# Expert routing rewritten in a mixture, Mamba, mixture kernel: per-block choices, 16-bit one-hots, and split expert weights kept in device memory

## The chip, the cores and the metric

The kernel runs on one core of a Trainium2 chip. The metric is the device time of one execution in microseconds (us), lower being better. A change of less than 0.3% can't be told from none by the measurement of this kernel.

## What is computed

```python
x = L0_attn_hidden_states                                  # (2, 1024, 512) float32
x = x + 0.5 * ffn(layernorm(x), gate_w, expert_w, expert_b)
x = x + attn(layernorm(x), ...)                            # a Mamba block, untouched by the change
x = x + 0.5 * ffn(layernorm(x), gate_w, expert_w, expert_b)   # the same weights again

def ffn(x, gate_w, expert_w, expert_b):    # 2048 tokens, D = 512, 8 experts, top 2
    logits = einsum('td,ed->te', xf, gate_w)
    top_w, top_i = top_k(logits, 2)
    top_w = softmax(top_w)
    gates = zeros((T, 8)).at[arange(T)[:, None], top_i].set(top_w)
    y = einsum('td,edo->eto', xf, expert_w) + expert_b[:, None, :]
    return einsum('te,eto->to', gates, y)
```

## The kernel before

The program has three blocks: the first mixture (`mixes[0]`), the Mamba block, and the second mixture (`mixes[1]`). All three are written engine by engine, with semaphores by hand; each engine's order is the order of its code, and nothing starts in a block before the one ahead of it has ended. Both mixtures are built by the same five functions (`mix_sync` for SyncE's queue, `mix_tensor`, `mix_scalar`, `mix_vector`, `mix_pool`) and run through the same stages:

1. Norm and logits. 16 tiles of 128 tokens, in 4 blocks (`NQ`) of 4 (`QT`). VectorE takes the statistics (L341) and writes the normed tile (L358); GpSimd does the inverse root (L363); TensorE turns the tile (L377), ScalarE copies it out (L522), TensorE multiplies two tiles at a time with the gate weights (L427, result 8 x 256), ScalarE copies that (L508) and TensorE turns it back (L435). SyncE's queue stores the normed tiles to `xn_rows` (L394).
2. Weights. The 8 experts' weights are loaded (L384, 1 MB each), rounded to the high part (`w_hi`, ScalarE, L515), and the low part is the difference (`w_lo`, L545): experts 2, 3 and 4 on GpSimd, the other five on VectorE. Both mixtures do it, from the same inputs.
3. Routing. VectorE takes the two best experts of each token (L590, L593), makes one-hots (L599), TensorE ranks (L456, L457), VectorE makes from ranks and bounds a slot for each choice (L611 to L641), and then a table that says which token fills each slot: one-hots of the slot's tile and of its place in the tile (L644, L648, and L559 on GpSimd), multiplied by TensorE (L463), copied at L656. `emap` (L651 to L654) is the expert of each slot tile.
4. Slot loop. 39 slot tiles of 128 slots, three buffers each (`U = 3`). GpSimd gathers the tile's tokens (L567), TensorE turns them (L473), ScalarE and VectorE make high and low part (L540, L673), TensorE does 12 products (L482), VectorE adds the bias (L681) and SyncE's queue stores the tile to `slots_out` (L399). `result` waits until the store that last used its buffer has landed (`m.y_out[u]`), and stands on VectorE between the low parts of the tiles that follow.
5. Pick. GpSimd gathers each token's two results (L703), VectorE adds them (L709, L716).

Of the kernel before, what the change touches and what calls it, by code (L numbers as in the profile page):

```python
# [20 lines left out]
P = 128  # L21
# [19 lines left out]
PAIR = 2  # L41
# [66 lines left out]
def build(nc, hidden, w_in, b_in, conv_w, conv_b, a_log, d_param, dt_bias, norm_w, w_out, b_out,  # L108
          mup, gate_w, expert_w, expert_b, out):
    ctx = ExitStack()  # L110
    with ctx:
# [9 lines left out]
        slots_out = nc.dram_tensor("slots_out", [MAX_SLOT_TILES * P, D], F32)  # L121
        a_rows = nc.dram_tensor("a_rows", [NT, NH * P], F32)
# [19 lines left out]
        iota_p = sb("iota_p", [P, P])  # L142
        token_id = sb("token_id", [P, NT])
# [14 lines left out]

        s_dve, s_pool = sem("dve_step"), sem("pool_step")
# [12 lines left out]
        class Norm:  # L172
# [30 lines left out]
        both_gate_taken, both_logits_done, both_best_ready, both_gate_exp = (  # L203
            sem("mix_gate_taken"), sem("mix_logits_done"), sem("mix_best_ready"), sem("mix_gate_exp"))
        both_sent_ready, both_ranks_done, both_map_ready, both_parts_ready = (
            sem("mix_sent_ready"), sem("mix_ranks_done"), sem("mix_map_ready"), sem("mix_parts_ready"))
        both_tile_ready, both_low_ready, both_high_ready, both_w_hi_made = (
            sem("mix_tile_ready"), sem("mix_low_ready"), sem("mix_high_ready"), sem("mix_w_hi_made"))
# [5 lines left out]
        class Mix:  # L214


            def __init__(self, n, turn):
# [7 lines left out]
                self.gate_taken = both_gate_taken  # L225
                self.logits_done = both_logits_done
# [5 lines left out]
                self.parts_ready = both_parts_ready  # L232
                self.tile_ready = both_tile_ready
# [17 lines left out]
            def allocate(self, stack):  # L251
# [11 lines left out]
                self.logits_T = [self.eb[0:NE, (NQ + q) * BLK:(NQ + q + 1) * BLK] for q in range(NQ)]  # L263
                self.slot_part_i = sb("slot_part_i", [P, 2, 2, NT], U32)
                self.slot_part = sb("slot_part", [P, 2, 2, NT])
                self.table = sb("table", [P, MAX_SLOT_TILES], U32)
                self.zeros = sb("zeros", [P, NT])
                self.lt = sb("lt", [P, P])
                self.total = sb("total", [P, 4, NE])
# [14 lines left out]

                with ExitStack() as early:
                    self.hot_low = sb("hot_low", [P, 2 * NT, P], F16, early)
                    self.hot_tile = sb("hot_tile", [P, 2 * NT, MAX_SLOT_TILES], F32, early)
                    self.hot_high = sb("hot_high", [P, 2 * NT, MAX_SLOT_TILES], F16, early)
                    hot_words = NT * P + 3 * NT * MAX_SLOT_TILES
                    sb("to_xt", [P, 2 * QT * D - hot_words], F32, early)  # L290
# [4 lines left out]
                    self.one_hot = sb("one_hot", [P, 2, NT, NE], F32, early)  # L295
                    self.sent = sb("sent", [P, NT, NE], F32, early)
                    self.rank = sb("rank", [P, NT, NE], F32, early)
                    self.counts = sb("counts", [P, NE, NT], F32, early)
                    self.offsets = sb("offsets", [P, NE, NT], F32, early)
# [80 lines left out]

        turn_banks, out_banks = [banks[0], banks[1], banks[7]], [banks[4], banks[5], banks[6]]
# [4 lines left out]

        def mix_sync(sp, m, last):
            nm = m.norm

            for q in range(NQ):  # L390
                for e in {0: (0,), 2: (1, 2, 3)}.get(q, ()):
                    load_expert(sp, m, e)
# [8 lines left out]
            for e in range(4, NE):  # L401
                load_expert(sp, m, e)
            sp.wait_ge(m.logits_done, m.at(1, 1))
            if m is mixes[0]:
                sp.wait_ge(params_T, 1)
# [12 lines left out]
        def mix_tensor(pe, m, after_logits=None):  # L418
            nm = m.norm

            def gate(h):

                pe.wait_ge(nm.xt_ready, nm.at(NT, (h + 1) * PAIR))
                if h >= 2:
                    pe.wait_ge(m.gate_taken, m.at(NT // PAIR, h - 1))
# [5 lines left out]
            def gate_turn(h):  # L431

                pe.wait_ge(m.gate_taken, m.at(NT // PAIR, h + 1))
                for t in range(h * PAIR, (h + 1) * PAIR):
                    last = nc.tensor.transpose(banks[6][:, t * NE:(t + 1) * NE], m.logits_T[t // QT][:, (t % QT) * P:(t % QT + 1) * P],  # L435
                                               ident[0:NE, 0:NE])
                return last
# [3 lines left out]
            for h in range(NT // PAIR):  # L441
# [4 lines left out]
                if h >= 2:  # L446
                    gate_turn(h - 2)
            gate_turn(NT // PAIR - 2)
            gate(NT // PAIR - 1)
            gate_turn(NT // PAIR - 1).then_inc(m.logits_done, 1)  # L450
            if after_logits:
                after_logits()

            pe.wait_ge(m.sent_ready, m.at(1, 1))
            flat = m.sent[:, :, :].rearrange("p t e -> p (t e)")
            nc.tensor.matmul(banks[3][:, 0:P], m.lt[:], flat, start=True, stop=True)  # L456
            nc.tensor.matmul(banks[3][:, P:2 * P], ones[:], flat, start=True, stop=True).then_inc(m.ranks_done, 1)  # L457

# [34 lines left out]
            pe.wait_ge(m.w_lo_made, m.at(NE, NE))  # L493
# [10 lines left out]
        def mix_scalar(act, m):  # L504
            nm = m.norm
            def take_gate(h):
                act.wait_ge(nm.xt_used, nm.at(NT // PAIR, h + 1))
                nc.scalar.copy(m.logits_T[h * PAIR // QT][:, h * PAIR % QT * P:(h * PAIR % QT + PAIR) * P],  # L508
                               banks[4 + h % 2][0:NE, 0:PAIR * P]).then_inc(m.gate_taken, 1)

# [6 lines left out]
            for h in range(NT // PAIR):  # L517
                for t in range(h * PAIR, (h + 1) * PAIR):
# [5 lines left out]
                    if t >= 2 * QT:  # L524
                        w_hi(t // QT - 2, [t % QT])
                if h:
                    take_gate(h - 1)
            take_gate(NT // PAIR - 1)
            for e in (2, 3):
                w_hi(e)  # L530
# [3 lines left out]
            for e in range(4, NE):  # L534
                w_hi(e)
# [11 lines left out]
        def mix_pool(pool, m):  # L547
            def pool_low(e):
                pool.wait_ge(m.w_hi_made, m.at(KD * NE, KD * (e + 1)))
                w_low(nc.gpsimd, m, e).then_inc(m.w_lo_made, 1)  # L550
# [5 lines left out]
            for j in range(2):  # L556
                hot = m.hot_high[:, j * NT:(j + 1) * NT, :]
# [12 lines left out]
        def mix_vector(dve, st, m, block_ready, after_norm=None, after_table=None):  # L570
# [86 lines left out]
            if after_table:  # L657
                after_table()
# [1229 lines left out]
```

## Time and profile before

| | |
|---|---|
| median of 3 runs | 1507.93 us (1505.29 to 1510.36) |
| profiled execution, its own time | 1507.64 us |
| its span, first to last instruction | 1505.8 us |
| TensorE busy | 1215.1 us, 81% |
| VectorE busy | 1076.5 us, 71% |
| mean granted TensorE clock | 0.902 |
| first mixture up to its first product | 0 to 84.7 us |
| second mixture up to its first product | 1243.4 to 1319.5 us |

Times in rows are microseconds from the span's start. PE is TensorE (PEld its weight loads), DVE VectorE, ACT ScalarE, POOL GpSimd, SP SyncE; a q behind a name is the engine's own sequencer or queue. A granted clock of 1.00 is 2.4 GHz and of 0.50 is 1.2 GHz. The profiled execution is 0.3 us from the median.

### The profile page before, as it was taken

The numbers are of one execution on the slowest core, as the hardware profiler recorded it, in microseconds if no ns is written. First come the engines' busy times: TensorE is split into PE (matmuls) and PEld (weight loads), VectorE is DVE, ScalarE is ACT, GpSimd is POOL, SyncE is SP. The second block draws the span as 40 slices with busy tenths as digits, with TensorE's granted clock in tenths as the row PEclk, the third lists the DMA queues.
The fourth block names the chain that finished last, engine by engine and source line by source line (L and its number), as shares of the span: only waits on it lengthen the run. The fifth ranks groups of instructions, "written<-read, shape, count | busy, mean of one in ns | idle before, by whom it ended". The sixth has DMA issues, their size and how long they took to land. (4 is left out here: it accounts for less than half of the span.)

```text
span 1505.8 us, 26560 instructions
## 1 busy us (share of the span) xinstructions
PE 1215.1 (81%) x7525; PEld 917.6 (61%) x7526; DVE 1076.5 (71%) x1635; ACT 544.5 (36%) x1227; POOL 409.3 (27%) x422
## 2 busy tenths in 40 slices
PE   6289960686689999999999999999999976199940
PEld 3168850565567767767677777676776744178830
DVE  5943337887578878888788888798787847933334
ACT  4311110367434444444344444444444415211100
POOL 1542227610112112121212121221222111632335
PEclk9689995798889999999999999999999978599975
DMA  9445546134623233223233332333232207355548
GB/s 330 176 121 165 155 131 190 42 133 164 190 76 103 82 94 92 81 77 115 78 90 90 82 111 71 92 88 101 66 113 59 59 0 274 132 146 160 161 133 264
DMA packets 113216, 183.99 MB, mean 122 GB/s; under 512 B 14094, under 2 KB 41338, under 8 KB 112918
## 3 DMA queue, kind: packets, MB, share of 16 engines
q1 hardware_dynamic: 101536, 146.14, 30.7%
q0 software_dynamic: 11360, 37.23, 9.8%
q8 instruction: 21, 0.34, 0.1%
q14 instruction: 21, 0.17, 0.0%
q10 hardware_dynamic: 278, 0.10, 0.0%
HBM read 137.28 MB, written 46.14 MB: 122 GB/s over the span
## 5 line engine op out<-in xcount | busy, mean ns | idle before, releaser
L1214 ACT ACTIVATE x_tok<-bank,dt_tok 128x64 f32<-128x64 f32 x512 | 118.7, 314 | 456.6 <-PE bank L1040 456.6
L1029 PE MATMUL bank<-xn_hi,w_hi 128*128 128x512 f32 x512 | 216.4, 423 | 12.8 <-DVE w_lo L1258 12.8
L1091 PE MATMUL bank<-wo_hi,y_both 128*128 128x512 f32 x512 | 203.4, 439 | 2.5 <-DVE xres L1335 2.5
L1029 PE MATMUL bank<-xn_lo,w_hi 128*128 128x512 f32 x512 | 202.7, 396 | 0.0
L1029 PE MATMUL bank<-xn_hi,w_lo 128*128 128x512 f32 x512 | 202.4, 395 | 0.0
L1384 POOL TENSOR_TENSOR b_dec<-b_tok,wts 128x128 f32<-128x128 f32 x128 | 57.2, 447 | 492.8 <-DVE wts L1298 492.8
L681 DVE TENSOR_TENSOR mix_y_sb<-bank,mix_eb 128x512 f32<-128x512 f32 x78 | 53.9, 692 | 160.2 <-PE bank L482 153.1
L1335 DVE SCALAR_TENSOR_TENSOR xres<-bank,rs_grp,xres 128x512 f32<-128x512 f32 x128 | 95.8, 748 | 85.7 <-PE bank L1091 78.4
L1298 DVE TENSOR_TENSOR_SCAN wts<-a_flat,ident 128x512 f32<-128x512 f32 x128 | 156.4, 1222 | 0.6 <-DMA a_flat<-a_rows 0.6
L1276 DVE SCALAR_TENSOR_TENSOR x_c<-x_raw,par,x_c 128x512 f32<-128x512 f32 x192 | 145.6, 759 | 11.0 <-DVE x_c L1276 4.3
L540 ACT CAST mix_xg_T_hi<-bank 128x512 fp32r<-128x512 f32 x78 | 45.7, 587 | 261.2 <-PE bank L473 261.2
L1308 DVE TENSOR_TENSOR wts<-wts,g_in 128x512 f32<-128x512 f32 x128 | 135.0, 1055 | 3.3 <-POOL b_dec L1384 2.3
L482 PE MATMUL bank<-mix_w_hi,mix_xg_T_hi 128*128 x312 | 131.9, 423 | 0.5 <-issue 0.5
L567 POOL DMA_INDIRECT mix_xg<-xn_rows,mix_table x78 | 80.6, 1033 | 175.9 <-PE bank L473 164.9
L482 PE MATMUL bank<-mix_w_hi,mix_xg_T_lo 128*128 x312 | 124.6, 399 | 0.0
L482 PE MATMUL bank<-mix_w_lo,mix_xg_T_hi 128*128 x312 | 124.6, 399 | 0.0
L1029 PEld LDWEIGHTS bank<-xn_hi,w_hi 128*128 128x128 f32 x512 | 97.5, 190 | 41.6 <-DVE w_lo L1258 13.2
L1091 PEld LDWEIGHTS bank<-wo_hi,y_both 128*128 128x128 f32 x512 | 102.4, 200 | 23.8 <-DVE xres L1335 4.7
L1029 PEld LDWEIGHTS bank<-xn_hi,w_lo 128*128 128x128 f32 x512 | 97.4, 190 | 21.8
L1029 PEld LDWEIGHTS bank<-xn_lo,w_hi 128*128 128x128 f32 x512 | 97.8, 191 | 16.8
L1091 PE MATMUL bank<-wo_lo,y_both 128*128 128x512 f32 x256 | 105.9, 414 | 0.0
L1063 PE MATMUL bank<-wts,x_tok 128*64 128x128 f32 x1024 | 86.2, 290 | 2.1 <-issue 1.2
(234 smaller groups left out, 2249.5 us busy)
## 6 DMA issues: line engine op xcount, KB each, us to landing
a_flat<-a_rows SPq DMA_DIRECT2D x128, 256.0 KB, 3.3
slots_out<-mix_y_sb SPq DMA_DIRECT2D x78, 256.0 KB, 3.3
mix_w_raw<-in_L_ffn_expert_w_dram SPq DMA_DIRECT2D x16, 1024.0 KB, 13.9
w_raw<-in_L_attn_W_in_dram SPq DMA_DIRECT2D x36, 256.0 KB, 2.9
xn_rows<-mix_xn SPq DMA_DIRECT2D x8, 1024.0 KB, 8.5
g_rows<-g_stage SPq DMA_DIRECT2D x16, 512.0 KB, 2.8
g_in<-g_rows SPq DMA_DIRECT2D x32, 256.0 KB, 2.7
c_ring<-c_rows SPq DMA_DIRECT2D x128, 64.0 KB, 2.2
```

Of the source, the lines that this page charges most:

```text
L482: last = nc.tensor.matmul(out_banks[u][:], m.xg_T[px][:, u, k, :], m.w[pw][:, ds(e * KD + k * D, D)], start=(k == 0 and n == 0), stop=(k = ...
L567: nc.gpsimd.indirect_dma_start(m.xg[:, n % U, :], None, xn_rows[:, :], bass.IndirectOffsetOnAxis(m.table[:, n:n + 1], 0)).then_inc(m.xg_in ...
L681: nc.vector.tensor_tensor(m.y_sb[:, u, :], out_banks[u][:], m.eb[:, ds(e, D)], ALU.add).then_inc(m.y_ready, 1)
L1029: last = nc.tensor.matmul(banks[i % 2][:], w_grp[pw][:, i, k, :], xn[px][:, k, b.tb * BLK:(b.tb + 1) * BLK], start=(k == 0 and n == 0), st ...
L1063: last = nc.tensor.matmul(banks[5 + j][h * HD:(h + 1) * HD, t], x_tok[:, c % 2, hh * HD:(hh + 1) * HD], wts[:, c, hh * P:(hh + 1) * P], st ...
L1091: last = nc.tensor.matmul(banks[7][:], y_part[py][:, j, i * P:(i + 1) * P], wo[pw][:, j, :], start=(j == 0 and n == 0), stop=(j == CT - 1 ...
L1214: last = nc.scalar.activation(x_tok[:, c % 2, h * HD:(h + 1) * HD], banks[2 + c % 2][:, h * HD:(h + 1) * HD], ACT.Copy, scale=dt_tok[:, ds ...
L1276: ins = nc.vector.scalar_tensor_tensor(dst, src[:, k:k + BLK], w[k], dst, ALU.mult, ALU.add)
L1298: nc.vector.tensor_tensor_scan(wts[:, c, :], a_rep[:, c, :], ident4[:], 0.0, ALU.mult, ALU.add).then_inc(scan_done, 1)
L1308: nc.vector.tensor_tensor(w, w, g_in[:, b.par, c * P:(c + 1) * P][:, None, :].to_broadcast([P, GH, P]), ALU.mult).then_inc(wts_ready, 1)
L1335: nc.vector.scalar_tensor_tensor(row, banks[7][:], rs_grp[:, b.par, i:i + 1], row, ALU.mult, ALU.add).then_inc(out_added, 1)
L1384: nc.gpsimd.tensor_tensor(b_dec[:, c % 2, :].rearrange("p (h n) -> p h n", h=GH), b_tok[:, b.par, c * NS:(c + 1) * NS][:, None, :].to_broa ...
```

## The change

- The gate product has the token tile as the stationary operand: 4 products of 128 x 8 a tile, into a bank for each block of 4 tiles (`gate_banks`). The copies L508 and the turns L435 are gone, and `PAIR` is 1.
- The choice of experts, its one-hots and their sum are made for each block of tokens, in a loop over `q`; in the first mixture a low part of expert `q` stands behind each of the first three blocks.
- `sent`, the running sum `cum`, `iota16`, `token16` and the one-hots of the table are 16-bit. The ranks come from a scan and three products; the eight scans over `counts` (L623) are gone, and `emap` is one comparison and one reduction in place of eight instructions.
- GpSimd no longer makes low parts or `hot_high`; VectorE does.
- The first mixture stores both parts of all experts to device memory (`keep_experts`, 16 stores of 1 MB on SyncE's queue, ahead of the slot loop's stores). The second mixture neither loads nor splits the weights: GpSimd fetches both parts (`fetch_expert`, 16 loads of 1 MB).

```diff
+        def fetch_expert(pool, m, e):
+            for p in range(2):
+                pool.dma_start(m.w[p][:, e * KD * D:(e + 1) * KD * D], w_parts[p][e * P:(e + 1) * P, :]).then_inc(w_back[e // 2], 16)
+
+        def keep_experts(sp, m):
+            sp.wait_ge(m.w_lo_made, NE)
+            for e in range(NE):
+                for p in range(2):
+                    sp.dma_start(w_parts[p][e * P:(e + 1) * P, :], m.w[p][:, e * KD * D:(e + 1) * KD * D].bitcast(F32)).then_inc(w_kept, 16)
...
-                for e in {0: (0,), 2: (1, 2, 3)}.get(q, ()):
+                for e in {0: (0, 1), 1: (2,), 2: (3, 4)}.get(q, ()) if m is mixes[0] else ():
...
+            if m is mixes[0]:
+                keep_experts(sp, m)
             with sp.Fori(0, SLOT_LOOPS) as i:
...
-                for k in range(KD):
-                    last = nc.tensor.matmul(banks[4 + h % 2][0:NE, 0:PAIR * P], gw_T[:, k, :], m.xt[:, h % 2, k, :],
-                                            start=(k == 0), stop=(k == KD - 1))
+                for t in range(h * PAIR, (h + 1) * PAIR):
+                    for k in range(KD):
+                        last = nc.tensor.matmul(gate_banks[t // QT][:, t % QT * NE:(t % QT + 1) * NE], m.xt[:, h % 2, k, t % PAIR * P:(t % PAIR + 1) * P],
+                                                gw_T[:, k, :], start=(k == 0), stop=(k == KD - 1))
...
+            nc.tensor.matmul(banks[3][:, P:P + NE], ones16[:], m.cum[:, :, NT - 1], start=True, stop=True)
+            nc.tensor.matmul(banks[3][:, 0:P], earlier16[:], sent, start=True, stop=False)
+            nc.tensor.matmul(banks[3][:, 0:P], ones16[:], cum, start=False, stop=True).then_inc(m.ranks_done, 1)
...
+            if m is mixes[0]:
+                pe.wait_ge(m.w_lo_made, NE)
+            else:
+                for n in range(NE // 2):
+                    pe.wait_ge(w_back[n], 64)
...
             for q in range(NQ):
                 norm_rstd(pool, m.norm, q)
-            pool_low(2)
-            pool_low(3)
...
+                if m is mixes[1]:
+                    fetch_expert(pool, m, 2 * q)
+                    fetch_expert(pool, m, 2 * q + 1)
...
+            for q in range(NQ):
+                tok = slice(q * QT, (q + 1) * QT)
+                dve.wait_ge(nm.xt_used, nm.at(NT // PAIR, (q + 1) * QT // PAIR))
...
+                if m is mixes[0] and q < NQ - 1:
+                    low_part(q)
...
+            tile = m.slot_part[:, 1, :, :].rearrange("p j t -> p (j t)")
+            st.then(nc.vector.tensor_tensor(m.hot_tile[:], iota16[:, None, 0:MAX_SLOT_TILES].to_broadcast([P, 2 * NT, MAX_SLOT_TILES]),
+                                            tile[:, :, None].to_broadcast([P, 2 * NT, MAX_SLOT_TILES]), ALU.is_equal))
...
+            if m is mixes[0]:
+                for e in range(NQ - 1, NE):
+                    low_part(e)
```

On SyncE's queue, at the end of the first mixture's stage 3, before (`slots_out` is the store of a slot tile):

```order
L384 DMA mix_w_raw<-in_L_ffn_expert_w_dram 128x4x512 x4
L406 DMA mix_eb<-in_L_ffn_expert_b_dram 128x4096
L407 UNCONDITIONAL_BRANCH
L407 ISA
L399 ISA
L399 DMA slots_out<-mix_y_sb 128x512
```

The same place now (the pair of L395 stands eight times in all; its last is shown):

```order
L384 DMA mix_w_raw<-in_L_ffn_expert_w_dram 128x4x512 x3
L415 DMA mix_eb<-in_L_ffn_expert_b_dram 128x4096
L395 DMA w_parts_hi<-mix_w_hi 128x2048
L395 DMA w_parts_lo<-mix_w_lo 128x2048
...
L418 UNCONDITIONAL_BRANCH
L418 ISA
L409 ISA
L409 DMA slots_out<-mix_y_sb 128x512
```

Sixteen stores of 1 MB now stand between the bias load and the first slot tile's store.

On GpSimd in the second mixture, before (`rstd` is the inverse root of a block; the four of them are one row):

```order
L363 TENSOR_TENSOR rstd<-var_eps,minus_half 128x4 x4
L545 TENSOR_TENSOR mix_w_lo<-mix_w_raw,mix_w_hi 128x2048 x2
L559 TENSOR_TENSOR mix_hot_high<-mix_hot_tile,token_id 128x624 x2
L545 TENSOR_TENSOR mix_w_lo<-mix_w_raw,mix_w_hi 128x2048
L567 DMA mix_xg<-xn_rows,mix_table 128x512 x39
```

Now, the first two blocks of it:

```order
L362 TENSOR_TENSOR rstd<-var_eps,minus_half 128x4
L389 DMA mix_w_hi<-w_parts_hi 128x2048
L389 DMA mix_w_lo<-w_parts_lo 128x2048
L389 DMA mix_w_hi<-w_parts_hi 128x2048
L389 DMA mix_w_lo<-w_parts_lo 128x2048
L362 TENSOR_TENSOR rstd<-var_eps,minus_half 128x4
L389 DMA mix_w_hi<-w_parts_hi 128x2048
```

Four fetches now stand between one block's inverse root and the next one's, and all 16 ahead of the first gather.

## Rows read from the trace of the kernel before

**Rows 1.** Chain of waits of the second mixture: start, length, piece

```profile
1276.89 0.30 PE bank L435 x2
...
1281.03 2.23 DVE mix_gate_e L595
1283.26 4.49 DVE mix_pick L597
...
1297.02 10.92 DVE mix_hot_low L648 x4
...
1319.52 4.11 PE bank L482 x12
...
1442.38 5.62 PE bank L482 x24
```

**Rows 2.** Timeline of VectorE in the first mixture's routing: start, length, instruction

```profile
41.15 0.29 DVE L588 COPY mix_logits<-bank 128x128 f32<-128x128 f32 x1 [1.12 <-PE bank L435]
...
53.66 0.29 DVE L611 COPY mix_rank<-bank 128x128 f32<-128x128 f32 x1 [0.66 <-PE bank L457]
...
59.31 1.46 DVE L644 TENSOR_TENSOR mix_hot_tile<-iota_p,mix_slot_part 128x1248 f32<-128x1248 f32 x1
60.68 11.00 DVE L648 TENSOR_TENSOR mix_hot_low<-iota_p,mix_slot_part 128x1024 f16<-128x1024 f32 x4
...
74.04 0.19 DVE L656 CAST mix_table<-bank 128x39 uint32<-128x39 f32 x1
...
76.21 6.70 DVE L545 TENSOR_TENSOR mix_w_lo<-mix_w_raw,mix_w_hi 128x2048 fp32r<-128x2048 f32 x3 [0.16 <-DVE parb L825]
```

**Rows 3.** Timeline of GpSimd in the second mixture

```profile
1246.84 1.01 POOL L363 TENSOR_TENSOR rstd<-var_eps,minus_half 128x4 f32<-128x4 f32 x1 [17.13 <-DVE var_eps L348]
...
1278.72 8.97 POOL L545 TENSOR_TENSOR mix_w_lo<-mix_w_raw,mix_w_hi 128x2048 fp32r<-128x2048 f32 x2 [17.72 <-ACT mix_w_hi L515]
...
1301.39 5.47 POOL L545 TENSOR_TENSOR mix_w_lo<-mix_w_raw,mix_w_hi 128x2048 fp32r<-128x2048 f32 x1
```

**Rows 4.** Instructions of single lines: engine, count, min/median/max in ns

```profile
L648 DVE TENSOR_TENSOR mix_hot_low<-iota_p,mix_slot_part x8: 1217/2253/5515, 60.7 to 1302.4; 128x1024 f16<-128x1024 f32 x8
L567 POOL DMA_INDIRECT mix_xg<-xn_rows,mix_table x78: 940/944/2606, 75.2 to 1433.0; - x78
```

**Rows 5.** Timeline of TensorE: turns and gate products; four products of one column

```profile
34.90 1.09 PE L377 MATMUL bank<-ident,mix_xn 128*128 128x128 f32 x8
35.93 1.89 PE L427 MATMUL bank<-mix_xt,gw_T 128*8 128x256 f32 x8
...
1156.79 1.02 PE L1078 MATMUL bank<-ones,z_c 128*128 128x1 f32 x8 [2.31 <-DVE state L1325]
```

**Rows 6.** Timeline of TensorE: products of slot tiles 0, 5 (first mixture), turns (second)

```profile
84.71 0.79 PE L482 MATMUL bank<-mix_w_hi,mix_xg_T_hi 128*128 x1 [0.21 <-issue]
...
103.39 0.48 PE L482 MATMUL bank<-mix_w_hi,mix_xg_T_hi 128*128 x1
...
1316.00 1.12 PE L473 MATMUL bank<-ident,mix_xg 128*128 128x128 f32 x4 [6.87 <-DMA mix_xg<-xn_rows,mix_table]
```

**Rows 7.** DMA from 1265 to 1285, then from 48 to 54 us: packets

```profile
DMA packets 3892, 7.74 MB, mean 387 GB/s; under 512 B 112, under 2 KB 112, under 8 KB 3892
...
mix_w_raw<-in_L_ffn_expert_w_dram SPq DMA_DIRECT2D x4, 1024.0 KB, 14.1
...
DMA packets 374, 2.52 MB, mean 420 GB/s; under 512 B 20, under 2 KB 20, under 8 KB 249
```

**Rows 8.** Stretches: length, busy time (instructions) of each engine, clock, DMA share, GB/s

```profile
92.00:217.00 125.00, 122.10 (x594) 98.73 (x592) 48.29 (x75) 21.12 (x36) 31.17 (x33) 1.00 0.53 152
1253.00:1254.00 1.00, 1.00 (x7) 0.75 (x6) 1.00 (x2) 0.65 (x2) 0.00 (x0) 0.70 1.02 387
```

**Rows 9.** The page: the result of a slot tile, and its store with median us to landing

```profile
L681 DVE TENSOR_TENSOR mix_y_sb<-bank,mix_eb 128x512 f32<-128x512 f32 x78 | 53.9, 692 | 160.2 <-PE bank L482 153.1
...
slots_out<-mix_y_sb SPq DMA_DIRECT2D x78, 256.0 KB, 3.3
```

More of the change, by code:

```diff
@@ L156, in build @@
         THREE = ((HI, HI), (HI, LO), (LO, HI))
+        w_kept = sem("w_kept")
+        w_back = [sem(f"w_back{n}") for n in range(NE // 2)]
         s_dve, s_pool = sem("dve_step"), sem("pool_step")
@@ L283, in allocate @@
                     self.xt = sb("xt", [P, 2, KD, PAIR * P], F32, early)
[L285 to L290, printed above, removed]
                     self.logits = sb("logits", [P, NT, NE], F32, early)
@@ L294, in allocate @@
                     self.pick = sb("pick", [P, 2, NT], F32, early)
[L295 to L299, printed above, removed]
+                    self.one_hot = sb("one_hot", [P, 2, NE, NT], F32, early)
+                    self.sent = sb("sent", [P, NE, NT], F16, early)
+                    self.cum = sb("cum", [P, NE, NT], F16, early)
+                    self.rank = sb("rank", [P, NE, NT], F32, early)
+                with ExitStack() as early:
+                    self.hot_low = sb("hot_low", [P, 2 * NT, P], F16, early)
+                    self.hot_tile = sb("hot_tile", [P, 2 * NT, MAX_SLOT_TILES], F16, early)
+                    self.hot_high = sb("hot_high", [P, 2 * NT, MAX_SLOT_TILES], F16, early)
+                    self.past = sb("past", [P, MAX_SLOT_TILES, NE], F32, early)
                 with ExitStack() as early:
@@ L618, in mix_vector @@
-            st.did(nc.vector.memset(m.bounds[:, 0:1], 0.0))
-            st.then(nc.vector.memset(m.total[:, 2, :], 0.0))
-            st.then(nc.vector.tensor_tensor_scan(m.bounds[:, 1:1 + NE], m.total[:, 1, :], m.total[:, 2, :], 0.0, ALU.add, ALU.add))
-            for e in range(NE):
-                st.did(nc.vector.tensor_tensor_scan(m.offsets[:, e, :], m.counts[:, e, :], m.zeros[:, 0:NT], m.bounds[:, e:e + 1],
-                                                    ALU.add, ALU.add))
-            st.wait()
@@ L646, in mix_vector @@
+            for j in range(2):
+                hot = slice(j * NT, (j + 1) * NT)
+                nc.vector.tensor_tensor(m.hot_high[:, hot, :], m.hot_tile[:, hot, :],
+                                        token16[:, :, None].to_broadcast([P, NT, MAX_SLOT_TILES]), ALU.mult).then_inc(m.high_ready, 1)
             low = m.slot_part[:, 0, :, :].rearrange("p j t -> p (j t)")
             for n in range(0, 2 * NT, HOT):
-                nc.vector.tensor_tensor(m.hot_low[:, n:n + HOT, :], iota_p[:, None, :].to_broadcast([P, HOT, P]),
+                nc.vector.tensor_tensor(m.hot_low[:, n:n + HOT, :], iota16[:, None, :].to_broadcast([P, HOT, P]),
@@ L649, in mix_vector @@
                                         low[:, n:n + HOT, None].to_broadcast([P, HOT, P]), ALU.is_equal).then_inc(m.low_ready, 1)
-            st.then(nc.vector.tensor_scalar(m.emap[:], tile_start[:], m.bounds[:, 1:2], None, ALU.is_ge))
-            for e in range(1, NE):
-                st.then(nc.vector.scalar_tensor_tensor(m.emap[:], tile_start[:], m.bounds[:, 1 + e:2 + e], m.emap[:], ALU.is_ge, ALU.add))
+            st.then(nc.vector.tensor_tensor(m.past[:], tile_start[:, :, None].to_broadcast([P, MAX_SLOT_TILES, NE]),
+                                            m.bounds[:, None, 1:1 + NE].to_broadcast([P, MAX_SLOT_TILES, NE]), ALU.is_ge))
@@ L654, in mix_vector @@
+            st.then(nc.vector.tensor_reduce(m.emap[:], m.past[:], AX_X, ALU.add))
             nc.vector.tensor_scalar(m.emap_i[:], m.emap[:], float(NE - 1), float(D), ALU.min, ALU.mult).then_inc(m.map_ready, 1)
```

174 lines of the change are left out of this document (73 added, 101 removed).

## The prediction

> **What bounds the kernel now.** I read the chain of waits of the second mixture first, then the timelines of VectorE, GpSimd and TensorE around the routing in both mixtures, then the DMA figures. The Mamba block in the middle has no edit in it, and I leave it out.
>
> Up to its slot loop each mixture hangs on one chain through VectorE: logits, choice, ranks, one-hots of the table, then a gather. In the second mixture it runs from 1277.2 to 1319.5 us [rows 1]. The reader is to see two places in it that are no work. `gate_e` takes 2.23 us and `pick` 4.49 us for a few dozen elements, and `pick` ends at 1287.75, as GpSimd's two low parts do (1278.72 + 8.97 = 1287.69) [rows 1, 3]. The four `hot_low` take 11.00 us, though one of them took 1.22 us at the fastest and 5.5 at the slowest [rows 2, 4]: 4.9 us of work and 6 of waiting beside GpSimd's multiplications and its third low part. Once the loop runs, TensorE is the bound: busy 122.1 of 125 us, at 2.4 GHz [rows 8]. A slot tile needs 3.2 us, and time lost there is not made up.
>
> In the first mixture the chain ends differently: three low parts on VectorE, 76.21 to 82.91, then the first product at 84.71 [rows 2, 6]. The DMA engines move 387 GB/s when saturated with rows of 2 KB, 420 while the bias with its long rows is in the mix [rows 7]. A single store alone moved 387 as well [rows 8]. A load of 1 MB, 2.7 us of bytes, lands after 14.1 us [rows 7]: one queue is worked off in order, and what is behind several megabytes waits for them. That row decides this case.
>
> **The change, first mixture.** Seven small conversions and memsets before the first statistics: +1.5 us (128 columns cost 0.29 [rows 2]). Gate products: before, two tiles took 1.09 + 1.89 us [rows 5]; four products with a full stationary tile and one column took 1.02, so two tiles become 1.09 + 2.04, less the turns back of 0.3 a pair [rows 1, 5]. I take +0.6 us over 16 tiles, and 0.8 gained at the end, where copy and turn back are gone. But the low part of expert 2 now stands ahead of the last block's choice. It needs ScalarE's last piece, which follows the last copy, and takes 2.2 us (6.70 / 3 [rows 2]), while TensorE's last two gate products take 2.04: the last block starts 1.6 us late. Sum: it starts at 44.1 instead of 41.15 us.
>
> From there: the choice for 16 tiles took 12.5 us up to the ranks (41.15 to 53.66 [rows 2]), of which 6.3 were the waits on GpSimd and about 1.3 TensorE. For one block 14 instructions are left of 38. At the same mean that is 1.8 us, at the upper end 4.9; I take 2.8, as short dependent ones don't overlap, and 1.0 for TensorE. From ranks to `hot_tile` 25 instructions took 5.65 us [rows 2], 13 are left: 3.0. `hot_tile` 1.4, the two `hot_high`, new on VectorE, 0.7 each by the same cost per element, four `hot_low` 4.8 at the row's fastest [rows 2, 4]. `emap` and table 1.4, where it was 2.5 (71.68 to 74.23 [rows 2]). The table is there at 59.9 instead of 74.2. Then gates and parameters 2.8, and five low parts of 2.23 us instead of three: the last ends at 73.9 instead of 82.9. The gather, issued at 60 us, hides behind them. **First term: -9.0 us** at the first product.
>
> The one-hots in 16 bits I cost at the 32-bit time, since the `hot_low` row already writes 16 bits and nothing in the trace shows a 16-bit input. The Trainium skill ("VectorE: DVE Perf Modes", What auto-detection actually checks) gives a two-input operation on 16-bit data double rate only where every tensor steps by 1; here one operand is repeated along the last dimension. So by that rule the price stays as I have it; with double rate the one-hots would be 3.7 us a mixture shorter.
>
> **The stores of the weights.** `keep_experts` starts when the last low part is made, as the slot loop does, and its 16.8 MB stand ahead of the first slot tile's store on the same queue. Six gathers (1.6 MB) share the engines meanwhile. At 400 GB/s, between the two rates, 45.9 us, and 1.5 to begin (between nothing and the 2.6 us that a tile's landing of 3.3 leaves beyond its bytes [rows 9]): over at 121.3 us. Store 0 lands 3.3 us later, 124.6. VectorE sits in `result` of tile 3, waiting for it, and the low part of tile 5 is queued behind: TensorE finishes tile 4 and stops. After the landing come one result and one low part, 0.7 us each [rows 9], so tile 5 starts at 126.2. Without the stores it would start at 103.39 - 9.0 = 94.4 [rows 6]. Stall 31.8 us, and 1.3 more for the products after it (the first tile took 4.11 us after an idle stretch, later ones 2.81 [rows 1]). **Second term: +33.1 us.** At 387 GB/s 1.5 more, at 420 2.2 less. Had it cover, it would cost nothing; the three output buffers cover only four tiles.
>
> **Second mixture.** Gates end 0.4 us later (no conversions here, two memsets less the old ones), the last block starts at once: 1276.9. Then 2.8 + 1.0 + 3.0 + 1.4 + 1.4 + 4.8: `hot_low` ends at 1291.3, where it ended at 1307.9 [rows 1]. Before, 11.6 us lay between that and the first product; with the shorter `emap` 10.4, so 1301.7: 17.8 us gained, if the weights are there. They come by a new way: 16.8 MB where 8.4 were loaded, with the 4.2 MB of `xn_rows` and 2.1 of the bias: 23.1 MB from 1247.85 (end of the first root [rows 3]) + 1.5, at 400 GB/s until 1307.0. The gather is behind them on GpSimd's queue: 0.7 us, then two turns of 1.12 [rows 6] and the gaps, 3.6 in all. First product at 1310.6 instead of 1319.5. **Third term: -8.9 us**; at 387 GB/s 1.9 less gained, at 420 2.8 more. ScalarE's and VectorE's splitting there is gone, but gives nothing beyond this: the fetch ends last. Each root is behind four fetches on GpSimd; at a gather's 0.94 us each, they fit between the blocks, which are 4.9 us apart. At 2.6 us [rows 4], or with a queue that fills, roots 3 and 4 come up to 9 us late, still hidden by the fetch.
>
> Sum: -9.0 + 33.1 - 8.9 = +15.2 us on the profiled execution's 1507.64, that is **1523 us** (1518 at 420, 1527 at 387). It was 0.3 us from the median of the runs.
>
> **Rivals.**
> - *The fetch is slower than a load* (0.2). It converts to the rounded type and its descriptors are written by GpSimd; no row shows such a transfer. At half rate, 200 GB/s, the fetch alone takes 84 us: the first product at about 1337, 17 us later than before, total +42, 1549 us. For it: a gather beside VectorE's low parts took 2.6 us to issue instead of 0.94 [rows 4]. Against: the gathers land normally. The Trainium skill ("SBUF — State Buffer", Who interferes with whom) has VectorE's two-port instructions block GpSimd from writing descriptors altogether.
> - *Faster: the slot tiles' stores pass the kept weights* (0.1). If VectorE got store 0 within 19.5 us more than without them, the terms would balance; with no stall at all the time is 1507.6 - 17.9 = 1490 us. It needs an order in one queue that the 14.1 us landing speaks against, or more than 550 GB/s.
> - *No difference* (0.1): 430 GB/s or more both ways, and double rate in the one-hots: stall 28, fetch not last, second mixture -17: +1 to +5 us, about 1510.
> - *As forecast* (0.6): 1513 to 1533.
>
> **How the numbers follow.** Within 0.3% is 1503.4 to 1512.5, what a measurement can't tell from no change. Faster has the second rival, 0.1; the same the third, 0.1; slower the rest, 0.8. The range goes from the third rival's 1508 to 1546, most of the way to the first rival's, leaving out 0.1 on either side.
>
> **What would show it.** Term 1: the table copied near 60 us, GpSimd without low parts, `gate_e` and `pick` at 0.2 us. Term 2: a hole in TensorE after five slot tiles, from about 94 to 126 us, ended by a `slots_out` store, with DMA at 400 GB/s. Term 3: `hot_low` ends near 1291 + 24, and TensorE waits for `w_back`; DMA saturated for 58 us from the first root on. Wrong would be: the hole missing, or short; a fetch under 300 GB/s; roots that come late enough that the choice ends last.

## The result

The changed kernel takes **1537.61 us** (median of 4, 1535.72 to 1541.30) against 1507.87 us of the kernel before in the same call: ratio 1.0202, 95% interval 1.0183 to 1.0220, slower by 30 us. The forecast was 1523 us, +15, in a range of 1508 to 1546. The profiled execution, the longest of the four, took 1541.3 us (span 1539.2, mean granted clock 0.899).

The extra 33 us of the two profiled executions split at three milestones:

| span of the program | before | after | difference | forecast |
|---|---|---|---|---|
| start to first product of the first mixture | 84.71 | 86.44 | +1.7 | -9.0 |
| from there to the first statistics of the second mixture | 1158.9 | 1189.5 | +30.6 | +33.1 |
| from there to its first product | 75.9 | 76.9 | +1.0 | -8.9 |
| from there to the end | 186.3 | 186.4 | +0.1 | 0 |

The first statistics of the second mixture stand at 1275.96 us. The loss that was forecast is there. The two gains are not.

**First span.** VectorE's timeline in the first mixture of the changed kernel, to set beside [rows 2]; a row gives start, length, line, instruction, and in brackets the idle time before it and what ended it:

```profile
53.06 2.29 DVE L538 TENSOR_TENSOR mix_w_lo<-mix_w_raw,mix_w_hi 128x2048 fp32r<-128x2048 f32 x1 [4.95 <-ACT mix_w_hi L512]
55.27 0.18 DVE L586 COPY mix_logits<-bank 128x32 f32<-128x32 f32 x1
...
58.28 0.17 DVE L607 TENSOR_SCALAR mix_total_i<-bank 128x8 int32<-128x8 f32 x1 [0.44 <-PE bank L454]
...
61.39 1.46 DVE L628 TENSOR_TENSOR mix_hot_tile<-iota,mix_slot_part 128x1248 f16<-128x1248 f16 x1
62.88 1.53 DVE L632 TENSOR_TENSOR mix_hot_high<-mix_hot_tile,token 128x624 f16<-128x624 f16 x2
64.32 4.62 DVE L636 TENSOR_TENSOR mix_hot_low<-iota,mix_slot_part 128x1024 f16<-128x1024 f16 x4
...
70.14 0.20 DVE L644 CAST mix_table<-bank 128x39 uint32<-128x39 f32 x1
...
72.93 11.10 DVE L538 TENSOR_TENSOR mix_w_lo<-mix_w_raw,mix_w_hi 128x2048 fp32r<-128x2048 f32 x5 [0.15 <-DVE parb L818]
```

Each step is as long as forecast (in brackets) or a little shorter: 3.0 us from the last logits to the ranks' return (3.8), 3.1 from there to `hot_tile` (3.0), `hot_low` 4.62 (4.8), five low parts 11.1 (11.2). But the row of the last logits stands at 55.27 us, not 44.1. All the lateness is in front of it, in the gates. TensorE's timeline there, beside [rows 5]:

```profile
28.71 1.09 PE L376 MATMUL bank<-ident,mix_xn 128*128 128x128 f32 x4
29.60 1.71 PE L437 MATMUL bank<-gw_T,mix_xt 128*128 128x8 f32 x8
31.16 1.09 PE L376 MATMUL bank<-ident,mix_xn 128*128 128x128 f32 x4
```

A tile every 2.45 us, where the old form takes two tiles in 3.06. One tile's turns (x4) take as long as two tiles' turns did before (x8, 1.09 us in both): TensorE itself is at half speed, in instructions that the change did not touch. Busy time by stretch (length; busy of PE, PEld, DVE, ACT, POOL with counts; granted clock; DMA share; GB/s) shows the lower level, 1.2 GHz, in the second mixture's gates, where the pace is the same 2.45 us. In the first mixture the printed clock reads 1.00 from 16 to 52 us, although the instructions have the lengths that go with 0.50 in the second; what I say of the clock there rests on their lengths.

```profile
107.00:130.00 23.00, 0.25 (x3) 0.01 (x1) 0.00 (x0) 0.58 (x1) 0.95 (x1) 0.60 1.01 422
...
1276.00:1314.00 38.00, 28.34 (x136) 27.95 (x136) 17.97 (x54) 7.02 (x12) 13.52 (x20) 0.50 0.90 342
```

**Second span.** The hole stands behind tile 4, as forecast, and is ended by what was forecast: tile 4 at 103.75, then nothing until VectorE's `result` of tile 3 gets its store's landing; the row above has DMA at 422 GB/s meanwhile. Counted from the first product, tile 5 comes 28.4 us later than before (31.8 forecast). TensorE's and VectorE's rows, beside [rows 6]:

```profile
86.44 0.79 PE L480 MATMUL bank<-mix_w_hi,mix_xg_T_hi 128*128 x1 [0.76 <-issue]
...
133.52 0.79 PE L480 MATMUL bank<-mix_w_hi,mix_xg_T_hi 128*128 x1 [26.27 <-DVE mix_xg_T_lo L666]
```

```profile
131.27 0.69 DVE L674 TENSOR_TENSOR mix_y_sb<-bank,mix_eb 128x512 f32<-128x512 f32 x1 [28.98 <-DMA slots_out<-mix_y_sb]
```

**Third span.** The chain of waits of the second mixture, beside [rows 1] (start, length, piece):

```profile
1288.91 24.59 DMA xn_rows<-mix_xn
...
1315.57 19.60 DMA xn_rows<-mix_xn
...
1338.55 4.55 DVE mix_hot_low L636 x4
...
1344.26 0.21 DVE mix_table L644
...
1352.81 5.18 PE bank L480 x12
```

`hot_low` ends 67 us into the mixture; 47.7 were forecast. In front of it are two stores of normed rows, of 24.6 and 19.6 us. `norm_apply` waits for the first two stores before it may write blocks 3 and 4, and `slot_part` for the last one, as VectorE's timeline has it:

```profile
1300.61 1.92 DVE L357 TENSOR_SCALAR mix_xn<-xres,mean,rstd 128x512 f32<-128x512 f32 x4 [8.65 <-DMA xn_rows<-mix_xn]
...
1313.63 1.92 DVE L357 TENSOR_SCALAR mix_xn<-xres,mean,rstd 128x512 f32<-128x512 f32 x4 [11.10 <-DMA xn_rows<-mix_xn]
...
1335.29 0.20 DVE L626 CAST mix_slot_part<-mix_slot_part_i 128x64 f16<-128x64 uint32 x1 [3.48 <-DMA xn_rows<-mix_xn]
```

Yet `gate_e` and `pick` are down to 0.16 and 0.17 us (2.23 and 4.49 before). The fetch itself came as forecast: the DMA of 1276 to 1340 us moved 23.10 MB at about 410 GB/s once started and was over about 62 us into the mixture (63.4 forecast), 6 us before the table.

### The profile page after: what moved, and what is told of

It is laid out like the page before. It is cut to its first block and busy times, and to the rows that moved or that the text cites. A ratio compares the mean times of both kernels' runs of the same rounds, so it can differ in the third digit from the quotient of the medians.

```text
span 1539.2 us, 26722 instructions
## 1 busy us (share of the span) xinstructions
PE 1244.9 (81%) x7619; PEld 967.9 (63%) x7620; DVE 1050.3 (68%) x1636; ACT 525.1 (34%) x1200; POOL 375.8 (24%) x428
## 5 line engine op out<-in xcount | busy, mean ns | idle before, releaser
L1269 DVE SCALAR_TENSOR_TENSOR x_c<-x_raw,par,x_c 128x512 f32<-128x512 f32 x192 | 144.7, 754 | 11.2 <-DVE x_c L1269 4.3
L553 POOL DMA_INDIRECT mix_xg<-xn_rows,mix_table x78 | 76.0, 974 | 303.7 <-PE bank L471 206.7
L480 PEld LDWEIGHTS bank<-mix_w_hi,mix_xg_T_hi 128*128 128x128 f32 x312 | 60.3, 193 | 45.2 <-issue 33.4
## 6 DMA issues: line engine op xcount, KB each, us to landing
w_parts_hi<-mix_w_hi SPq DMA_DIRECT2D x8, 1024.0 KB, 17.5
```

The lines of the kernel that those rows point to most:

```text
L480: last = nc.tensor.matmul(out_banks[u][:], m.xg_T[px][:, u, k, :], m.w[pw][:, ds(e * KD + k * D, D)], start=(k == 0 and n == 0), stop=(k = ...
L553: nc.gpsimd.indirect_dma_start(m.xg[:, n % U, :], None, xn_rows[:, :], bass.IndirectOffsetOnAxis(m.table[:, n:n + 1], 0)).then_inc(m.xg_in ...
L1269: ins = nc.vector.scalar_tensor_tensor(dst, src[:, k:k + BLK], w[k], dst, ALU.mult, ALU.add)
```

## The experiments

Twelve kernels. This table holds what the milestones of their profiled executions say; "first" is the first mixture's first product, "middle" the time from it to the second mixture, "second" from there to its first product. The ratio is to the kernel before as it ran beside each one, with medians from 1505.2 to 1510.6 us; so medians of different rows compare only to a few microseconds.

| kernel | median us | ratio to before (95%) | first | middle | second |
|---|---|---|---|---|---|
| before | 1507.9 | | 84.7 | 1158.9 | 75.9 |
| changed | 1537.6 | 1.020 (1.018 to 1.022) | 86.4 | 1189.5 | 76.9 |
| 1 routing only | 1508.0 | 0.999 (0.998 to 1.001) | 85.9 | 1157.2 | 74.9 |
| 2 weights only | 1543.3 | 1.022 (1.018 to 1.025) | 86.8 | 1193.6 | 80.8 |
| 3 new gate product only | 1530.7 | 1.015 (1.011 to 1.018) | 95.8 | 1150.4 | 87.4 |
| 4 changed, old gate product | 1530.3 | 1.013 (1.010 to 1.016) | 75.4 | 1191.3 | 76.4 |
| 5 changed, keeping spread | 1512.5 | 1.004 (1.002 to 1.007) | 85.6 | 1160.6 | 76.3 |
| 6 changed, fetch late | 1538.3 | 1.022 (1.016 to 1.028) | 85.9 | 1186.0 | 76.3 |
| 7 = 4 + 5 + 6 | 1501.6 | 0.997 (0.994 to 1.000) | 74.5 | 1161.9 | 76.2 |
| 8 routing only, old gate product | 1480.5 | 0.984 (0.978 to 0.989) | 74.7 | 1153.2 | 63.6 |
| 9 = 1 + 16-bit filler | 1529.1 | 1.017 (1.014 to 1.020) | 97.6 | 1150.8 | 87.4 |
| 10 = 1 + 32-bit filler | 1507.2 | 1.002 (1.000 to 1.005) | 90.7 | 1155.4 | 74.3 |
| 11 changed, 2 KB packets | 1539.4 | 1.022 (1.020 to 1.025) | 86.5 | 1192.0 | 73.0 |
| 12 = 4 + 5 + 11 | 1501.6 | 0.994 (0.992 to 0.997) | 74.2 | 1156.6 | 73.4 |

The middle holds the Mamba block, without any edit, and lies between 1150 and 1162 us where nothing is kept or the keeping is spread. So a difference of less than some 12 us in it is not read as anything.

**1, 2: the halves apart.** 1 is the changed kernel without `keep_experts` and `fetch_expert`; 2 is the kernel before with them.

```diff
-            if m is mixes[0]:
-                keep_experts(sp, m)
...
-                    fetch_expert(pool, m, 2 * q)
-                    fetch_expert(pool, m, 2 * q + 1)
```

> This is the changed kernel without the second half of its change: the first mixture keeps no weights in device memory, and the second loads and splits its expert weights as the first does. Theory (the time is lost to three separate things: the keep stall of the first mixture, about 26.5 us; the gate products of either mixture, which run at half the TensorE clock and cost about 14 us in each; and the stores of the normalized rows that starve beside the fetch): the routing rework by itself only balances, since its 14 us in the gate products are about what the choices, ranks and one-hots give back. First mixture +1.7 us as in the changed kernel, second mixture about -0.3 us, so about 1508.5 us against 1507.9 before. Rival (the cost sits in the routing rework as such, and the kept weights only add to it little): above 1525 us.

> This is the kernel before with the second half of the change alone: weights kept after the first mixture's split and fetched in the second. Its second mixture fetches with one semaphore for all experts, which changes no wait that ends last. Theory: the keep stall costs some 27 us in the first mixture, and in the second the stores of the normalized rows starve beside the fetch, as in the changed kernel, for 4 to 6 us: about 1540 us. Rival (the fetch is worth something once the gate phase is the old one, which leaves the stores more slack): the second mixture gains up to 10 us, 1522 to 1527 us.

Both came out by the theory, 1508.0 and 1543.3 us. The whole net loss belongs to the kept weights, and they make the second mixture longer with the old gate product too: the stores of the normed rows land after 20.4 us (8.4 before) and the norm waits 10.2 and 9.8 us for them. But the routing rework, made to shorten both mixtures, gives nothing, which the next two explain.

**3, 4: the gate product.** 3 is the kernel before with the new product, shown here; 4 is the changed kernel with the old one. In 4 the load of the bias also waits for the choice, as the logits that are to be turned lie in its buffer.

```diff
-                for k in range(KD):
-                    last = nc.tensor.matmul(banks[4 + h % 2][0:NE, 0:PAIR * P], gw_T[:, k, :], m.xt[:, h % 2, k, :],
+                for k in range(KD):
+                    last = nc.tensor.matmul(banks[6][:, h * NE:(h + 1) * NE], m.xt[:, h % 2, k, :], gw_T[:, k, :],
```

> This is the kernel before with only the gate product turned round, as in the change: 4 products of 8 columns per tile with the normalized tile as the stationary operand, in place of 4 of 256 columns for two tiles and 2 turns. Theory (the gate phase runs at the lower clock, so that a weight load and its product cost twice what they would at the higher one): each mixture's gates take about 14 us longer, 2.45 us per tile instead of 1.53: about 1536 us. Rival (the pace per tile is that of what surrounds it, not of this product): within 3 us of 1508 us.

> This is the changed kernel with the gate product in its old form (4 products of 256 columns for two tiles, then 2 turns of the logits), the rest of the change as it stands. Theory: the first mixture gets its 14 us back up to what the split allows (first product near 76 us instead of 86.4), while the second is held by the stores of the normalized rows beside the fetch and gains only 2 to 4 us: about 1524.6 us. Rival (stores and fetch are hidden, and the gate product alone is what the second mixture misses): 14 us from each, about 1510 us.

3 has the tiles 2.45 us apart and both first products some 11 us later (the ranks are back at 64.77 us instead of 53.66); its median is 20 us above the kernel before that ran beside it, where the theory gave 28 and the rival at most 3. Its profiled execution, 1520.9 us, is the lowest of four that reach 1534.3, with a short middle. 4 puts the first product at 75.39 us, where 75.7 was forecast. TensorE's rows of 4, with the turns at 136 ns each again:

```profile
30.49 1.09 PE L381 MATMUL bank<-ident,mix_xn 128*128 128x128 f32 x8
31.51 1.89 PE L444 MATMUL bank<-mix_xt,gw_T 128*8 128x256 f32 x8
```

The total of 4 is 7 us below the changed kernel's, or 10 if each is set against the kernel before that ran beside it; the theory gave 13, the rival 27. The 11 us of the first mixture are there. The second mixture gives 0.4, since two stores of normed rows still took 24.7 and 19.6 us in its chain.

**5: the stall.** One keeping store behind every second result store.

```diff
-                keep_experts(sp, m)
+                for n in range(MAX_SLOT_TILES):
+                    store(n // U, n % U)
+                    if n % 2 == 1 and n < 4 * NE:
+                        e, p = n // 4, n // 2 % 2
+                        sp.dma_start(w_parts[p][e * P:(e + 1) * P, :], ...)
```

> This is the changed kernel with its 16 keeping stores of 1 MB no longer queued ahead of the slot tiles' result stores on SyncE: one of them stands behind every second result store instead. Theory (the 26.5 us in front of tile 5 are the result stores' wait behind 16.8 MB on their own queue, and nothing else): no idle time of more than 2 us in front of any tile's product between 86 and 230 us, and 26.5 us less in all, about 1511 us. Rival (the 16.8 MB cost their time wherever they stand, since gathers and stores of the tiles go through the same DMA engines): at most half of it comes back, above 1524 us.

The theory holds: 1512.5 us, 6 above the kernel before that ran beside it, where the changed kernel was 30 above. Between 86 and 230 us TensorE waits 2.4 us in nine pieces, none over 0.5 (26.3 in one piece in the changed kernel), although the same 16.8 MB pass (256 GB/s on average). Median landing of a result store is 3.9 us, against 20.5 for those between 84 and 134 us in the changed kernel. The bytes were never the cost; their place in the queue was.

**6, 7: the fetch moved back.** All 16 fetches behind the fourth root; 7 adds the edits of 4 and 5.

```diff
-                if m is mixes[1]:
-                    fetch_expert(pool, m, 2 * q)
-                    fetch_expert(pool, m, 2 * q + 1)
+            if m is mixes[1]:
+                for e in range(NE):
+                    fetch_expert(pool, m, e)
```

> This is the changed kernel with the 16 fetches of the second mixture issued together behind the fourth reciprocal root instead of four behind each. Theory (the stores of the normalized rows share the DMA engines with the fetch and get a fifth of them, so that the norm's third and fourth block wait 8.65 and 11.1 us for their buffers): those waits go, and the fetch, later by some 10 to 15 us, still lands before the first product: 7.1 us less, about 1530.5 us. Rival (what ends last is the fetch itself): the first product moves later by the delay of the fetch, 1541 to 1550 us.

> This is the changed kernel with all three suspects mended at once: the old gate product, the keeping stores spread behind the result stores, the fetches behind the fourth root. Theory (the three costs are separate): with the old gate product alone it came to 1530.3 us; 27.4 us go with the stall and about 10 with the starved stores, so about 1493 us. Rival (the fetch becomes the bound of a second mixture as short as that, since 16.8 MB need some 41 us at 410 GB/s and begin only 20 us into it): 1500 to 1508 us.

In 6 the theory is right on its waits and wrong on the time, and 1538.3 us is in the range of neither. The stores land after 10.6 us and the norm's two waits are gone, but the fetch now ends later, and the gathers stand behind it on GpSimd's queue. The chain of 6, then TensorE's timeline of 7, where the table is ready 55 us into the mixture and TensorE waits 17.5 us more:

```profile
1334.31 10.14 DMA mix_xg<-xn_rows,mix_table
1344.50 1.98 PE bank L471 x8
```

```profile
1308.93 1.97 PE L499 MATMUL bank<-ident,mix_xg 128*128 128x128 f32 x8 [17.55 <-DMA mix_xg<-xn_rows,mix_table]
```

7 comes to 1501.6 us, in the rival's range: with a short routing chain, the fetch is the bound. The last of its normed stores, issued beside the fetch, still took 26.1 us, hidden behind it.

**8: the rework without kept weights, old gate product.** The edits of 1 and 4 together.

> This is the kernel with the routing rework alone (no weights kept or fetched) and the gate product in its old form. Theory (the rework is worth some 10 us in each mixture once the gate products run at the old pace; in the changed kernel they hide it): against the routing rework with the new gate product (1508.0 us) the first product comes 10.5 us earlier in each mixture, about 1487 us. Rival (the second mixture is held by the split of the weights that it loads itself, and not by the routing): only the first mixture's 10.5 us, about 1497.5 us.

The best kernel of the study, 1480.5 us, 1.6% faster than before. The first products come 11.2 and 11.4 us earlier than in kernel 1, where the theory gave 10.5 each; that the total is lower than the theory's 1487 us is as much as the middle scatters. The second mixture's first product stands 63.6 us into it instead of 75.9, though all eight experts are loaded, rounded and subtracted there again. What is last is VectorE's low parts (TensorE's timeline):

```profile
1290.28 1.11 PE L490 MATMUL bank<-ident,mix_xg 128*128 128x128 f32 x4 [4.79 <-DVE mix_w_lo L560]
1291.48 0.79 PE L499 MATMUL bank<-mix_w_hi,mix_xg_T_hi 128*128 x1
```

**9, 10: is it the clock, and do the small products set it?** Kernel 1 with work added behind each tile's gate products, into unused columns, read by nobody.

```diff
+                    for n in range(8):      # 9
+                        nc.tensor.matmul(gate_banks[t // QT][:, P:2 * P], earlier16[:], iota16[:], start=True, stop=True)
+                    for n in range(4):      # 10
+                        nc.tensor.matmul(gate_banks[t // QT][:, P:2 * P], ident[:], le[:], start=True, stop=True)
```

> This is the routing rework alone with the new gate product (1508.0 us), and behind each tile's four gate products stand eight products of 128 columns of 16-bit numbers into unused columns of the same bank, which nothing reads. Theory (the products of 8 columns leave TensorE's columns so little at work that it is granted the lower clock; columns of filler raise it): turns of one tile 0.55 us instead of 1.09, gate products 0.86 instead of 1.71, tiles 1.7 us apart instead of 2.455, about 11 us less in each mixture: 1486 to 1490 us, in spite of the added work. Rival (the clock is not set by what the filler adds; more work at the same clock): tiles about 3.3 us apart, 13 us more in each mixture, about 1535 us.

> The same with a stronger filler: four 32-bit products of 128 columns behind each tile's gate products, as much work as the tile's turns. Theory (clock raised by the columns at work): tiles 2.1 us apart, about 6 us less in each mixture, 1496 us. Rival (clock unmoved): tiles 4.1 us apart, 27 us more in each mixture, about 1560 us. [...]

9 is the rival's: filler of 16 bits left the clock at 0.50 in the second mixture, tiles 3.23 us apart, each first product 12 us later than in kernel 1. 10 is the theory's there: granted clock 1.00 from 1262 to 1285 us, and every instruction at little over half its length, so that a tile with four products more takes 2.22 us instead of 2.45. TensorE's timelines of 9, then of 10:

```profile
1272.35 1.06 PE L376 MATMUL bank<-ident,mix_xn 128*128 128x128 f32 x4
1273.21 1.71 PE L435 MATMUL bank<-gw_T,mix_xt 128*128 128x8 f32 x8
1274.77 1.01 PE L438 MATMUL bank<-iota,earlier 128*128 128x128 f16 x8
```

```profile
31.26 2.06 PE L438 MATMUL bank<-le,ident 128*128 128x128 f32 x8
...
39.37 1.14 PE L438 MATMUL bank<-le,ident 128*128 128x128 f32 x8
40.34 0.60 PE L376 MATMUL bank<-ident,mix_xn 128*128 128x128 f32 x4
40.77 0.96 PE L435 MATMUL bank<-gw_T,mix_xt 128*128 128x8 f32 x8
```

In the first mixture of 10 the same instructions go from the slow to the fast length near 34 us, in the middle of the gates; before that it paid for four slow tiles and part of a fifth, 4.27 us apart. Its first product comes 4.8 us later there than in kernel 1 and 0.6 us earlier in the second mixture, so 10 in all only equals kernel 1 (1507.2 against 1508.0) and not the 1496 expected.

**11, 12: the stores beside the fetch.** `w_parts` laid out as rows of 2 KB; 12 adds the edits of 4 and 5.

```diff
-[NE * P, KD * D], F32) for p in ("hi", "lo")]
+[NE * KD * P, D], F32) for p in ("hi", "lo")]
...
-                pool.dma_start(m.w[p][:, e * KD * D:(e + 1) * KD * D], w_parts[p][e * P:(e + 1) * P, :])
+                pool.dma_start(m.w[p][:, e * KD * D:(e + 1) * KD * D].rearrange("p (k o) -> p k o", k=KD),
+                               w_parts[p][e * KD * P:(e + 1) * KD * P, :].rearrange("(k p) o -> p k o", p=P))
...
```

> This is the changed kernel with the kept weights laid out so that each packet of the fetch holds 2 KB instead of 8 KB; the packets of the normalized rows' stores hold 2 KB as before. Theory (in the changed kernel both queues moved the same number of packets, 974 and 975 between 1290 and 1312 us, but 7.06 against 1.93 MB: the engines take turns by packet, and the size decides the share): with equal packets the stores get half, their median landing falls from 21.2 to about 11 us, and the norm's waits of 8.65 and 11.1 us go. The fetch ends no earlier, so the gathers wait for it as where the fetch was issued late, and the time stays at 1534 to 1539 us. Rival (the fetch's queue has precedence whatever its packets): landing stays above 18 us, time as the changed kernel's, or longer by what small packets cost.

> This is the kernel with the kept weights at their best as the runs so far have it: old gate product, keeping stores spread behind the result stores, fetches behind each root as in the change, and their packets of 2 KB, so that the normalized rows' stores get half of the engines. Theory (with gate pace and starved stores both gone, only the fetch's end is left in front of the first product, as the prediction's third term had it): the fetch begins some 6 us into the second mixture and moves 23.1 MB at about 372 GB/s, so the gathers land 69 us into it and the first product stands at 72 to 73 us, 3 to 4 us better than with the late fetch (76.15 us; 1501.6 in all): about 1498 us, and still slower than the routing rework without kept weights (1480.5). Rival (something else than fetch and stores ends at 76 us in every kernel that fetches): the first product stays at 76 to 77 us, 1502 us.

DMA queues between 1290 and 1312 us (packets, MB, share of 16 engines), changed kernel and then 11; q0 has the fetch, q1 the stores and the bias:

```profile
q0 software_dynamic: 974, 7.06, 79.7%
q1 hardware_dynamic: 975, 1.93, 26.1%
```

```profile
q0 software_dynamic: 2295, 4.55, 64.2%
q1 hardware_dynamic: 1813, 3.61, 49.2%
xn_rows<-mix_xn SPq DMA_DIRECT2D x3, 1024.0 KB, 11.0
```

The stretch of 11 begins 2.5 us earlier in its mixture; from 1293 to 1315 us, as deep in it as the first stretch, the queues moved 2218 and 1999 packets, 4.41 and 3.99 MB. The stores' part of the bytes goes from 21% to 44%, or 47% there. They land after 11.1 us in the mixture's median (21.2 before the edit), the norm's waits shrink to 3.3 and 3.5 us, and the first product comes 3.8 us earlier into the mixture (73.0). What ends last is then the fetch: the gather behind it lands after 6.6 us, against 3.9 in the changed kernel. The total did not fall with it (1539.4 us): the small packets take more to keep and fetch (375 GB/s over the fetch, 1284 to 1344 us, against 409 in the changed kernel's, 1282 to 1338; idle in front of tile 5 29.8 us against 26.3). 12 has its first product at 73.4 us, close to the theory (72 to 73), and the wait in front of it is the gather's, 17.9 us. Its median of 1501.6 us is the rival's number, but its runs go from 1491.9 to 1507.1, too wide to tell the two apart. It is 0.6% below the kernel before, where kernel 8 is 1.6% below.

## Why the prediction was wrong

The direction was right, and 1537.6 us lies inside the range. But the range was made wide for a slow fetch, which did not come; the change was twice as large as forecast because two of the three terms failed.

- **First term, -9.0 us, measured +1.7.** The step that failed is the gate pace: "four products with a full stationary tile and one column took 1.02, so two tiles become 1.09 + 2.04". That row [rows 5] is from the Mamba block, where the granted clock was 1.00 (1152 to 1158 us); I took the clock along with it into a stretch of which these products are most of the work. They ran at the pace of 1.2 GHz, and the turns between them too: 2.45 us per tile, 14 us over a mixture. At 2.4 GHz the price was right: in kernel 10 a tile's four gate products take 0.96 us. With the old product the term is -9.3 (kernel 4). The other steps of the term are right within a microsecond; the 1.6 us for expert 2's low part are 1.5 in kernel 4, and hidden behind the slow gates in the changed kernel.
- **GpSimd's contention.** Right. `gate_e` and `pick` fell to 0.17 us and `hot_low` from 11.00 to 4.62. Kernel 2 shows it with VectorE's code as it was before: in its first mixture, with GpSimd's low parts, they take 2.31, 4.57 and 11.01 us, in its second, without them, 0.17, 0.20 and 6.70, the last still beside GpSimd's two `hot_high`. The Trainium skill ("SBUF — State Buffer", Who interferes with whom) has VectorE and GpSimd share one pair of ports under an exclusive lock; with GpSimd's multiplications gone, the waits are gone. The one-hots kept their 32-bit price too (`hot_tile` 1.46 us with inputs of 32 bits and of 16), as the Trainium skill ("VectorE: DVE Perf Modes", What auto-detection actually checks) has it.
- **Second term, +33.1 us, measured +30.6** (32.4 and 34.7 in kernels 4 and 2). Tile 5 was held up by 28.4 us, where 31.8 were forecast; the rest is within the scatter of the middle. Mechanism and cover right; kernel 5 removes it by moving the stores alone.
- **Third term, -8.9 us, measured +1.0.** The step that failed is "the fetch ends last". The stores of the normed rows, which I had counted as bytes, are also waited for: `norm_apply` of block 3 needs store 1 landed, and `slot_part` the last one. Beside the fetch they were starved and took about 20 us instead of 8.4, so the table came 68.3 us into the mixture, with the fetch over at 62. This alone takes the whole gain: with the old gate product the mixture is only 0.4 us shorter (4). The slow gates are hidden behind it, and behind the fetch where that ends last: with them and without them the first product stands within 0.5 us (changed and 4, 6 and 7, 11 and 12). By themselves they would have cost some 3 of the 8.9 us, an estimate: with slow gates and no starved stores the table stands 61.5 us into the mixture (kernel 1), and 8.6 us lay between table and first product, 70.1 in all where 67.0 was forecast. With both mended and the fetch begun early (12), the fetch does end last, but at 73.4 us, not at 67. Its 2 KB packets at 380 GB/s (1237 to 1297 us), against 409, make 4 us of that for 23.1 MB, an estimate; the other 2 are open.
- **Rates.** Right: fetch with conversion and stores together at 410 GB/s, so the slow-fetch rival is out; GpSimd issued a fetch in 0.55 to 0.8 us, and no root came late. (At 387 GB/s the prediction's own terms give 1526 us, not 1527.) The other two rivals fell too: no store passed the kept weights, and DMA moved 422 GB/s in the stall and 409 in the fetch, not 430; nor were the one-hots at double rate.

The direction rested on the second term alone. That the two gains were real in kind, kernel 8 shows: -10.0 and -12.3 us up to the first products, with the old gate product and without any fetch.

## What to carry to other kernels

Before a matmul with many columns is turned into one with few, take its price from a row at the clock that a stretch full of such products is granted, not from a row in a busy neighbourhood; the neighbours' length pays too. Bulk stores belong behind the small stores that a loop waits for, piece by piece: the same 16.8 MB held a tile up by 28 us in one block, and TensorE waited 2.4 us in all when they were spread. And of every transfer that is put beside a bulk transfer ask who waits for its landing, not only how many bytes it adds.

## What the runs showed of the hardware

- Two queues with work shared the engines packet by packet: 974 and 975 packets in 22 us, with 7.06 and 1.93 MB. With packets of equal size the bytes went 4.41 to 3.99 MB (11, 1293 to 1315 us). The Trainium skill ("DMA: Bandwidth & Descriptors", Queues, rings and completion order) says that each engine goes round the queues that have work and changes only at packet boundaries; what the trace calls a packet here is one row of 8 or 2 KB, and by this count the trace agrees.
- With a fetch that writes the rounded type at work and the normed stores beside it, the engines moved about 410 GB/s with rows of 8 KB, and 375 to 380 with rows of 2 KB. Before, traffic in rows of 2 KB moved 387 [rows 7].
- The clock that is printed for a stretch can lag. In the first mixture of kernel 10 it reads 1.00 from 12 to 50 us, while the same instruction goes from 2.06 to 1.14 us near 34; in the changed kernel's first gates it reads 1.00 with turns of 1.09 us a tile, which go with 0.50 in the second mixture. There the length of a known instruction (turns of a tile 1.09 or 0.55 to 0.60 us) is the better witness.
- In the second mixture, eight 16-bit products of 128 columns per tile did not change the granted 0.50; with four 32-bit ones of 128 columns it rose to 1.00. What lies between was not tried.
